# Two-layer interaction network on one core: PSUM banks, staging of rows and feature folds laid out anew

**Profiler page.** The page is one execution under the profiler, slowest core; times in us unless marked ns, Lnnn a source line. Parts: engine busy times, 40 slices in busy tenths (PEclk is TensorE's granted clock), DMA queues, the critical chain, the costliest instruction groups (busy, mean ns, idle before and its releaser), DMA issues.

```text
span 960.9 us, 13378 instructions
## 1 busy us (share of the span) xinstructions
PE 905.2 (94%) x3752; PEld 688.6 (72%) x3752; DVE 746.5 (78%) x2281; ACT 699.0 (73%) x2295; POOL 706.6 (74%) x422
## 2 busy tenths in 40 slices
PE   1389999999999999999999999999999999999979
PEld 0257777776777777776777777776777777777755
DVE  4046988789878887789888777888988778877891
ACT  4067777778777777778877777777877777787752
POOL 6747888897888888887788888967566667667652
PEclk9999999999999999999999999999999999999989
DMA  6000000000000000000000000000000000000000
GB/s 171 13 6 4 4 4 4 4 4 2 3 4 3 3 3 3 4 3 3 3 3 4 2 4 4 3 2 0 2 1 1 0 1 1 1 1 1 1 1 0
DMA packets 9330, 6.81 MB, mean 7 GB/s; under 512 B 4279, under 2 KB 7959, under 8 KB 9256
## 3 DMA queue, kind: packets, MB, share of 16 engines
q0 software_dynamic: 4096, 2.11, 1.6%
q1 hardware_dynamic: 4002, 3.28, 1.3%
q10 hardware_dynamic: 1158, 0.57, 0.2%
HBM read 5.95 MB, written 0.00 MB: 6 GB/s over the span
## 4 chain that ended last, share of the span: by engine, by line
PE 89%; DVE 5%; POOL 3%; issue 2%; ACT 1%; DMA 1%
PE bank L310 24%; PE bank L311 23%; PE bank L314 23%; PE bank L278 11%; PE bank L269 3%; POOL sb_emb L208 3%; DVE sb_acc L620 1%; PE bank L263 1%; PE bank L378 1%; DVE sb_xn L552 1%; PE bank L346 1%; PE bank L274 1%; DVE sb_tail_raw L547 1%; PE bank L336 1%; PE bank L335 1%
## 5 line engine op out<-in xcount | busy, mean ns | idle before, releaser
L473 ACT ACTIVATE sb_prod<-bank,sb_emb 128x128 f32<-128x128 f32 x2048 | 584.1, 372 | 192.3 <-PE bank L314 184.4
L620 DVE SCALAR_TENSOR_TENSOR sb_acc<-bank,sb_emb,sb_acc 128x128 f32<-128x128 f32 x1792 | 500.0, 342 | 97.3 <-PE bank L314 96.6
L310 PE MATMUL bank<-sb_w_hi,sb_c_hi 128*128 128x512 f32 x1024 | 453.9, 443 | 8.2 <-ACT sb_prod L473 7.1
L219 POOL TENSOR_TENSOR sb_gpair<-sb_prod 128x1024 f32<-128x1024 f32 x128 | 313.4, 2448 | 194.9 <-ACT sb_prod L473 193.0
L314 PE MATMUL bank<-sb_w_hi,sb_c_lo 128*128 128x512 f32 x1024 | 402.7, 393 | 0.0
L311 PE MATMUL bank<-sb_w_lo,sb_c_hi 128*128 128x512 f32 x1024 | 402.7, 393 | 0.0
L310 PEld LDWEIGHTS bank<-sb_w_hi,sb_c_hi 128*128 128x128 f32 x1024 | 193.5, 189 | 78.8 <-ACT sb_prod L473 17.6
L311 PEld LDWEIGHTS bank<-sb_w_lo,sb_c_hi 128*128 128x128 f32 x1024 | 193.6, 189 | 65.4 <-issue 29.0
L314 PEld LDWEIGHTS bank<-sb_w_hi,sb_c_lo 128*128 128x128 f32 x1024 | 192.8, 188 | 42.8 <-DVE sb_c_lo L558 0.4
L222 POOL TENSOR_TENSOR sb_gsum<-sb_gpair 128x512 f32<-128x512 f32 x128 | 185.8, 1452 | 10.0
L208 POOL DMA_INDIRECT sb_emb<-tbl,sb_ids x128 | 128.5, 1004 | 28.1 <-issue 15.9
(11 more groups left out here) (69 smaller groups left out, 270.5 us busy)
## 6 DMA issues: line engine op xcount, KB each, us to landing
sb_emb<-tbl,sb_ids POOLq DMA_INDIRECT x128, 2.4
sb_wt<-W_top SPq DMA_DIRECT2D x2, 512.0 KB
sb_w0m<-w_a ACTq DMA_DIRECT2D x1, 256.0 KB
sb_w0m_b<-w_b ACTq DMA_DIRECT2D x1, 256.0 KB
sb_ids<-ids SPq DMA_DIRECT2D x1, 64.0 KB, 3.0
sb_wt_d<-W_top SPq DMA_DIRECT2D x1, 32.0 KB
sb_dense<-dense_ctx SPq DMA_DIRECT2D x1, 32.0 KB
sb_w0t<-w_a ACTq DMA_DIRECT2D x1, 24.0 KB
```

The lines of the kernel that those rows point to most:

```text
L219: nc.gpsimd.tensor_tensor(out=gpair[:, :], in0=both[:, 0:2 * BANK], in1=both[:, 2 * BANK:4 * BANK], op=ALU.add).then_inc(sums, 1)
L310: nc.tensor.matmul(bank[:, :], hi, w1_hi[:, cols], start=True, stop=False)
L473: last_product = nc.scalar.activation(prod[:, k % PROD_RING, cols], bank[:, cols], ACT.Copy, scale=emb[:, t, h, d0 + c:d0 + c + 1])
L620: ins = nc.vector.scalar_tensor_tensor(out=half, in0=source, scalar=x_h, in1=half, op0=ALU.mult, op1=ALU.add)
```

**Old kernel.**

| what | value |
|---|---|
| time, median of 3 runs | 964.64 us (962.99 to 965.27) |
| the profiled execution, its own time | 962.74 us |
| its span | 960.9 us |
| TensorE busy (PE) | 905.2 us, 94% |
| VectorE busy (DVE) | 746.5 us, 78% |
| ScalarE busy (ACT) | 699.0 us, 73% |
| GpSimd busy (POOL) | 706.6 us, 74% |
| chain that ended last, TensorE's share | 89% |
| a multiply-accumulate of VectorE, 128x128 | x1792, 342 ns each by their records (overlapping), 500.0 us busy |
| a product of ScalarE, 128x128 | x2048, 372 ns each by their records (overlapping), 584.1 us busy |
| the three steps that finish a group on VectorE (L573, L577, L585) | 1845, 717, 939 ns |
| a native first-layer matmul (L278), two records | 591 ns a record, x256 |

**Computes.**

```python
e = jnp.stack([tbl_f[ids[:, f]] for f in range(32)], axis=1)      # (512, 32, 32)
for W in (filter_0, filter_1):          # (1, 32*32, 128) and (1, 32*128, 128)
    z = jnp.einsum('bhd,bmd->bhmd', x0, prev).reshape(b, h * m, d)
    cur = jax.nn.relu(jnp.einsum('bpd,pn->bnd', z, W[0]))
    prev = cur
    outs.append(cur)
z = jnp.sum(jnp.concatenate(outs, axis=1), axis=-1)               # (512, 256)
h = jnp.concatenate([z, dense_ctx], axis=1)
h = jnp.maximum(h @ W_top1 + b_top1, 0.0)
h = jnp.maximum(h @ W_top2 + b_top2, 0.0)
y = h @ W_top3
```

**Patch.**

- One PSUM bank (`ps_u`) is for pair sums and transposes alone; the product banks of ScalarE and of VectorE are rings of three each.
- `xn` holds two groups instead of two tiles. Its rows are made for each group, two groups ahead, in six small operations at steps of their own; the two copies of the tail's high part are one activation.
- The order inside a group is by 16 steps, each with a bank for ScalarE, then the insertions, then a bank for VectorE.
- Features are folded per tile, in the second group of the next tile; `f2b` uses the buffer `w0m`, and `s_half` is a buffer of its own.
- There are 16 warm-up matmuls instead of 28, 12 early gathers of tile 1 instead of 8, three instead of four banks to split the second filter, and the second transposes of the start stand behind the first layer.
- The first layer's native matmuls are the same.

```diff
-ACT_RING, DVE_RING, PROD_RING = 3, 4, 2 * ACT_C
+STEPS, STEPS_CHUNK = D_GROUP * HQ // 2, HQ // 2
+ACT_RING, DVE_RING, PROD_RING = 3, 3, 2 * STEPS_CHUNK
...
-SUMS_AT = {(0, 1): 0, (0, 4): 1, (0, 7): 2, (1, 2): 3}
-TAIL_L1_AT = (0, 6)
-PAIRS_L1_AT = {(1, 0): 0, (1, 4): 1, (1, 7): 2, (2, 2): 3}
-TURN_AT = (2, 4)
-HIGH_AT, LOW_AT = (2, 6), (3, 0)
-
-PIECES = {0: (slice(0, 4), slice(4, 8), slice(8, DIM))} | {t: (slice(0, DIM // 2), slice(DIM // 2, DIM)) for t in range(1, TILES)}
-STAGE_GROUP, STAGE_PLACES = GROUPS_TILE - 2, ((0, 2), (1, 0))
-FIRST_GATHERS = 8
-WARM_UPS, WARM_AFTER = 28, 28
-LO_CHUNKS, LO_RING = 8, 4
+SUMS_AT = {0: 0, 3: 1, 6: 2, 9: 3}
+L1_AT = {4: 0, 7: 1, 10: 2, 13: 3}
+TURN_AT = 12
+X_HIGH_AT, T_HIGH_AT, HIGH_AT = 1, 4, 13
+TAIL_MADE_AT, X_LOW_AT, T_LOW_AT, LOW_AT, S1_AT = 1, 2, 5, 13, 15
+FINISH_AT = {7: 0, 8: 1, 10: 2}
+FOLD_AT = {4: 0, 11: 1, 12: 2, 14: 3}
+FIRST_GATHERS = 12
+WARM_UPS, WARM_AFTER = 16, 28
+LO_CHUNKS, LO_RING = 8, 3
...
-        ps_c1, ps_act, ps_dve = banks[0], banks[1:1 + ACT_RING], banks[1 + ACT_RING:]
+        ps_c1, ps_u, ps_act, ps_dve = banks[0], banks[1], banks[2:2 + ACT_RING], banks[2 + ACT_RING:]
...
# TensorE
             def group(g):
                 pe.wait_ge(hi_ready, g + 1)
...
+                for s in range(STEPS):
+                    k, hq = STEPS * g + s, 2 * (s % STEPS_CHUNK)
+                    if k >= ACT_RING:
+                        pe.wait_ge(products, k + 1 - ACT_RING)
+                    products_bank(g, s, hq, ps_act[k % ACT_RING], act_full)
+                    if g + 1 < GROUPS:
+                        if s in SUMS_AT:
+                            pair_sums(g + 1, SUMS_AT[s])
+                        if s in L1_AT:
+                            if L1_AT[s] == 0:
                                 tail_layer1(g + 1)
...
+                            pairs_layer1(g + 1, L1_AT[s])
+                    if g + 2 < GROUPS and s == TURN_AT:
+                        turn(g + 2)
+                    if g == GROUPS - 1 and s == TURN_AT:
+                        turn_features(EARLY, ps_c1)
+                    if k >= DVE_RING:
+                        pe.wait_ge(stt_done, H_BANK * (k + 1 - DVE_RING))
+                    products_bank(g, s, hq + 1, ps_dve[k % DVE_RING], dve_full)
...
             turn(0)
             for kq in range(KQ):
-                pair_sums(0, kq, ps_dve[kq])
+                pair_sums(0, kq)
             tail_layer1(0)
-            turn(1)
             for kq in range(KQ):
                 pairs_layer1(0, kq)
+            turn(1)
...
# ScalarE, behind the products of step s
+                        if s in SUMS_AT:
+                            square(g + 1, SUMS_AT[s])
+                        if s == HIGH_AT:
+                            high_part(g + 1)
+                    if g + 2 < GROUPS:
+                        if s == X_HIGH_AT:
+                            x_high_part(g + 2)
+                        if s == T_HIGH_AT:
+                            tail_high_part(g + 2)
+                        if s == TURN_AT:
                             evacuate(g + 2)
...
# VectorE, behind the multiply-accumulates of step s
+                    if g + 1 < GROUPS:
+                        if s == LOW_AT:
                             low_part(g + 1)
...
+                        if s == S1_AT:
+                            add_s1(g + 1)
+                    if g + 2 < GROUPS:
+                        if s == TAIL_MADE_AT:
+                            make_tail(g + 2)
+                        if s == X_LOW_AT:
+                            x_low_part(g + 2)
+                        if s == T_LOW_AT:
+                            tail_low_part(g + 2)
+                    if g >= 1 and s in FINISH_AT:
+                        finish(g - 1, FINISH_AT[s])
+                    if g > GROUPS_TILE and g % GROUPS_TILE == 1 and s in FOLD_AT:
+                        fold_tile(t - 1, FOLD_AT[s])
+                    if g == GROUPS - 1 and FOLD_AT.get(s, 2) < 2:
+                        fold_tile(TILES - 1, FOLD_AT[s])
```

More of the change, by code:

```diff
@@ L24 @@
 X_HI, X_LO = slice(0, FIELDS), slice(FIELDS, 2 * FIELDS)
[L25 removed]
+T_LO = slice(2 * FIELDS + TAIL, 2 * FIELDS + 2 * TAIL)
 ROWS = 2 * FIELDS + 3 * TAIL
 TAIL_AT, TAIL_LO_AT = 2 * FIELDS, 3 * FIELDS
[L29 to L32, removed]
[L33 to L50 removed]
+STEPS, STEPS_CHUNK = D_GROUP * HQ // 2, HQ // 2
+ACT_RING, DVE_RING, PROD_RING = 3, 3, 2 * STEPS_CHUNK
+STT_N = STEPS * H_BANK
+SUM_N = 2 * D_GROUP
+SUMS_AT = {0: 0, 3: 1, 6: 2, 9: 3}
[8 more added lines that the diff above has]
+LO_CHUNKS, LO_RING = 8, 3
 EARLY = slice(0, TILES - 1)
@@ L56, in mlp_part @@
     return 0 if tiles == EARLY else 1
[L59 to L63, removed]
 def gathers_at(g, c):
@@ L75, in gathers_at @@
     return [(t, f)] if t < TILES else []
[L78 to L91, removed]
 def cin_tower(nc, dense, ids, tables, w_top1, b_top1, w_top2, b_top2, w_top3, w0_a, w0_b, w1, out):
@@ L106, in cin_tower @@
         emb = sb("emb", [P, TILES, FIELDS, DIM])
-        xn = sb("xn", [P, 2, DIM, ROWS], f32r)
-        tail_raw = sb("tail_raw", [P, DIM, TAIL])
+        xn = sb("xn", [P, 2, D_GROUP, ROWS], f32r)
+        tail_raw = sb("tail_raw", [P, 2, D_GROUP, TAIL])
         xt = sb("xt", [P, 2, D_GROUP * P], f32r)
@@ L113, in cin_tower @@
         w0m_b = sb("w0m_b", [P, KQ, MAPS])
-        w0q = sb("w0q", [P, KQ, MAPS])
+        w0q = w0m_b
         w0t = sb("w0t", [P, MAPS])
@@ L175, in cin_tower, with sums_bank @@
         W0_DMAS, MLP_DMAS = 4, 7
[L176 to L181, removed]
+        def sums_bank(n, kq):
+            return ps_act[kq - 1] if n == 0 and kq else ps_u
         block = ctx.enter_context(nc.Block())
@@ L216, in add_products @@
                     pool.wait_ge(folded, g)
-                pool.wait_ge(products, ACT_N * g + ACT_C * (c + 1))
-                both = prod[:, (c % 2) * ACT_C:(c % 2 + 1) * ACT_C, :].rearrange("p k n -> p (k n)")
+                pool.wait_ge(products, STEPS * g + STEPS_CHUNK * (c + 1))
+                both = prod[:, (c % 2) * STEPS_CHUNK:(c % 2 + 1) * STEPS_CHUNK, :].rearrange("p k n -> p (k n)")
                 nc.gpsimd.tensor_tensor(out=gpair[:, :], in0=both[:, 0:2 * BANK], in1=both[:, 2 * BANK:4 * BANK],
@@ L249, in _, with pair_sums @@
         def _(pe):
[L250 to L255, removed]
             def turn(n):
[L258 to L261, removed]
+                pe.wait_ge(staged, 2 * (n + 1))
+                if n >= 1:
+                    pe.wait_ge(squared, KQ * n)
                 for c in range(D_GROUP):
-                    last = nc.tensor.transpose(bank[0:ROWS, c * P:(c + 1) * P].bitcast(f32r), xn[:, t % 2, d0 + c, :], ident_r[:, :])
+                    last = nc.tensor.transpose(ps_u[0:ROWS, c * P:(c + 1) * P].bitcast(f32r), xn[:, n % 2, c, :], ident_r[:, :])
                 last.then_inc(turned, 1)
-            def pair_sums(n, kq, bank):
+            def pair_sums(n, kq):
                 if kq == 0:
                     pe.wait_ge(evacuated, n + 1)
-                nc.tensor.matmul(bank[:, :], pick[0:ROWS, kq, :], xt[0:ROWS, n % 2, :], start=True, stop=True).then_inc(summed, 1)
+                elif n >= 1:
+                    pe.wait_ge(squared, KQ * n + kq)
+                nc.tensor.matmul(sums_bank(n, kq)[:, :], pick[0:ROWS, kq, :], xt[0:ROWS, n % 2, :],
+                                 start=True, stop=True).then_inc(summed, 1)
             def tail_layer1(n):
@@ L277, in pairs_layer1, with products_bank @@
                 pe.wait_ge(squared, KQ * n + kq + 1)
-                last = nc.tensor.matmul(ps_c1[:, :], w0q[:, kq, :], squares[:, kq, :], start=False, stop=kq == KQ - 1)
-                if kq == KQ - 1:
-                    last.then_inc(l1_done, 1)
+                nc.tensor.matmul(ps_c1[:, :], w0q[:, kq, :], squares[:, kq, :], start=False,
+                                 stop=kq == KQ - 1).then_inc(l1_steps, 1)
+            def products_bank(g, s, hq, bank, full):
+                c = s // STEPS_CHUNK
+                hi, lo = (x[:, g % 2, c * P:(c + 1) * P] for x in (c1_hi, c1_lo))
+                cols = slice(hq * BANK, (hq + 1) * BANK)
+                nc.tensor.matmul(bank[:, :], hi, w1_hi[:, cols], start=True, stop=False)
+                nc.tensor.matmul(bank[:, :], hi, w1_lo[:, cols], start=False, stop=False)
+                if hq == 0 and s == 0:
+                    pe.wait_ge(lo_ready, g + 1)
+                nc.tensor.matmul(bank[:, :], lo, w1_hi[:, cols], start=False, stop=True).then_inc(full, 1)
@@ L282, in group @@
             def group(g):
                 pe.wait_ge(hi_ready, g + 1)
[L284 to L292, removed]
-                                tail_layer1(g + 1)
[L294 to L314, removed]
@@ L319, in turn_features @@
                     pe.wait_ge(c1_free, GROUPS)
-                pe.wait_ge(mlp_fold, 4 * (part + 1))
+                pe.wait_ge(mlp_fold, 4 * tiles.stop)
```

(184 more changed lines are left out.)

39 lines of the change are left out of this document (5 added, 34 removed).

**Estimate beforehand.** TensorE was taken to bound the kernel, so only its standstills could go: 8 us staging, 6 us start, 7 us last fold, against 2 us of waits on VectorE. 964.6 - 21 + 2 = 945.6, forecast as 945 us, between 938 and 954.

**Effect.** Run time went down by 2.5%.

| what | before | after |
|---|---|---|
| time, median | 964.76 us (962.99 to 965.27, 4 runs) | 940.09 us (939.97 to 940.42, 4 runs) |
| ratio after to before | | 0.9748 (95% interval 0.9731 to 0.9765) |
| the profiled execution, its span | 960.9 us | 938.3 us |
| PE busy | 905.2 us | 897.4 us |
| DVE busy | 746.5 us | 788.7 us |

The change saves 24.7 us in the medians and 22.6 us between the two profiled executions. VectorE works 42 us more and the kernel is still faster, because TensorE sets the time. The windows of TensorE answer to the earlier trace rows: each is one whole group of the kernel after, and the last is group 31 up to the end of its last product matmul, 0.07 us past the first matmul of the MLP (stretch, length, busy with matmul records, clock, DMA share, GB/s).

The account below looks back on a forecast made before the run.

Parts of the forecast that it names:

- Ordinary groups cannot get shorter: Ordinary groups, about 27 us each: TensorE is busy all the time with unchanged matmuls, so no time can go there.
- Lumps of staging: Groups staging half a tile at once, for three tiles: ScalarE and VectorE fall behind, about 3 us each; 8 us less.
- The small stagings: Each group: staging in small pieces should fit into the idle time of ScalarE and VectorE, giving the 8 us.
- The start: Before and in group 0: fewer warm-ups, second transposes behind the first layer, no big staging piece of tile 0; 6 us less.
- The fold in the last group: Last group: TensorE idle 5.65 us behind the fold of three tiles, then 1.5 us at lower clock; 7 us less.
- The smaller ring: VectorE's ring, one bank smaller, with later group-finishing steps: short waits of TensorE, 2 us added.
- The lag of 2 us in every group: Steps 7, 8 and 10, which finish a group: VectorE estimated to lag by 2 us, with nearly that much to spare.
- the feared 23 us: Lags exceed VectorE's ring of three, TensorE waits 0.75 us in each of 31 groups: 968 us; chance of slower 0.04.
- the sum: Whole kernel: 21 us saved in three stretches, 2 us added for waits on VectorE; 964.6 - 21 + 2 = 945.6 us.

**Why the forecast held, and where it missed.**

The kernel went from 964.8 to 940.1 us; 945 was forecast, with a range of 938 to 954, so the time lies inside. The main cause is that TensorE, which sets the time, no longer stands still in three places: staging of half a tile at once (8.6 us in three groups, of which it waited 7.1 for late products of ScalarE, and 1.2 us in group 0), the fold of three tiles in the last group (7.1 us) and the start (5.1 us). Made alone in the kernel before, the staging per group saved 7.0 us, the folds per tile 8.2 and the shorter start 8.3; all three together saved 20.6 of the 24.7 us. The new order of the work inside a group, with one tail activation instead of two and a few small edits, is worth another 6.3 us (944.8 us with the three parts in the old order and 938.5 with the new order, both with the old banks); which of these it is was not shown. The new bank layout costs 1.5 us.

- *Ordinary groups cannot get shorter, as TensorE is always busy there.* Held: 27.00 us before, 26.975 after. But this hid a gain: with the rows staged per group in the old order, groups last 27.13 us, and about 4.5 us would have been given back over 30 groups. In the kernel after that does not happen, even with a group's staging all at one step (940.1 us, groups of 26.96).
- *Lumps of staging cost three groups about 3 us each, 8 us in all.* Held: 29.7, 29.7 and 30.2 us became 26.975, together 8.6 us.
- *The small stagings fit into idle time.* Held in the kernel after, but not in the old order, and with less room than I took for granted. They are not small on VectorE: the operation that makes x's low part took 1.43 us on average, not the 0.39 it takes at the start, before GpSimd adds anything, and VectorE is busy for 789 us instead of 747.
- *The start gives 6 us.* Held: 5.07 us up to group 0 and 1.24 in group 0, so 6.3. With the short start alone group 0 still took 28.6 us, and with the staging per group alone 27.4, so the second part belongs to the staging.
- *The fold in the last group costs 7 us, by idle time and a lower clock.* The mechanism held, the size was somewhat small: the last group shrank by 7.9 us with the folds per tile alone and VectorE's ring of four. In the kernel after it shrank by 7.1.
- *The smaller ring costs 2 us in short waits.* The mechanism was right, the size somewhat large and the place wrong: with the old banks put back, VectorE's ring of four among them, the kernel took 938.5 us, 1.5 less, nearly all in the last group; the other groups have none of it. The lag of 2 us in every group, from which the term came, left no wait of TensorE there, and the feared 23 us did not come. The 7.1 us of the last group already contain this cost, and they match the 7 us forecast for the folds alone; against the traces the sum is therefore too low by the full 2 us.

The step that missed is therefore the sum. It had 19 us where the traces have 22.6: 2 us from the term for the ring, 1.2 from the groups, 0.4 from the rest. The other 2 us of the medians are a cost of the kernel before that its profiled execution did not show, and that the forecast had no term for: most executions of it ran at a mean clock of 0.993 or less and took 964.7 to 967.6 us, while the one that gave the rows ran at 0.996 and took 962.7. Sum and clock loss together left the forecast 5 us too high, of the 7 us that the range allowed on that side; that the clock loss was no larger is luck. With 16 warm-ups and the second transposes moved, alone, all four executions were at 0.996 and within 1 us; the kernel after is at 1.0 in all four, and within 0.5 us.

**What to carry to other kernels.**

When one engine is busy all the time in the ordinary stage and its own work stays the same, list the start times of the repeated groups: the few that are longer, and the two ends, hold nearly all that can be gained, and their sum forecast this change within 4 us in 23. Cut lumps of work on the feeding engines into one piece for each group, and look at the order into which they go: here nearly the same pieces (one activation fewer) cost 0.15 us a group in one order and nothing in another. A wait of some us costs more than its length if the clock falls behind it, and in only some executions; compare the mean clock of all executions before taking one profile for the whole.

**What the runs showed of the hardware.**

A VectorE operation with two inputs in SBUF that starts during an addition of GpSimd ends only behind it. Timeline of the kernel after, VectorE beside two additions of GpSimd:

```profile
299.89 1.30 POOL L193 TENSOR_TENSOR sb_gsum<-sb_gpair 128x512 f32<-128x512 f32 x1
300.82 0.50 DVE L528 TENSOR_TENSOR sb_tail_raw<-sb_emb 128x64 f32<-128x64 f32 x1
301.27 2.40 POOL L200 TENSOR_TENSOR sb_gfold<-sb_gsum 128x1024 f32<-128x1024 f32 x1
302.29 1.55 DVE L533 TENSOR_TENSOR sb_xn<-sb_emb,sb_xn 128x128 fp32r<-128x128 f32 x1
```

The subtraction of 128x128 lasts from 302.29 to 303.84 us, just past the end of GpSimd's addition at 303.67. Of its 32 executions, 29 start during such an addition, and each of these ends 0.16 or 0.17 us behind it. At the start, with no addition running, the same operation took 0.39 us:

```profile
46.04 0.39 DVE L533 TENSOR_TENSOR sb_xn<-sb_emb,sb_xn 128x128 fp32r<-128x128 f32 x1 [0.18 <-ACT sb_xn L391]
```

The kernel before has the same operation on 128x512, once beside an addition and once without one:

```profile
225.37 1.60 POOL L222 TENSOR_TENSOR sb_gsum<-sb_gpair 128x512 f32<-128x512 f32 x1
225.75 2.05 DVE L549 TENSOR_TENSOR sb_xn<-sb_emb,sb_xn 128x512 fp32r<-128x512 f32 x1
...
671.80 1.03 DVE L549 TENSOR_TENSOR sb_xn<-sb_emb,sb_xn 128x512 fp32r<-128x512 f32 x1
```

So the price is a wait for each operation and hardly grows with its size: 1.0 us on 128x512 (2.05 against 1.03), 1.2 us on 128x128 (a median of 1.55 against 0.39). Over the same elements in all, 32 operations instead of 9 took 45.8 us instead of 13.6, and VectorE's multiply-accumulates, which take one input from PSUM, kept their time (342 and 339 ns). The Trainium skill ("SBUF — State Buffer", SBUF: two separate sides) describes the pair of SBUF ports that VectorE and GpSimd share as "an exclusive lock, not a bandwidth split", held for the whole instruction of whoever starts first, and names a VectorE operation with two SBUF inputs beside a GpSimd operation that reads SBUF as such a case; the rows above agree.
